# Making the next cross attention's values in the small stages before it, and keeping four expert weight buffers, in a four-layer perceiver on one core

## The edit

The values of layers 1, 2 and 3 get a tile and a weight buffer of their own that live throughout the kernel. Each layer's value weight is fetched behind the keys of the attention before. The 16 units of two key tiles each are made and copied in banks 6 and 7 during the stages between two cross attentions; what is left over is made in the layer norm of the cross attention itself. Layer 0 keeps its way. The columns of ones are written once at the start. Layer 2's experts have four weight buffers in place of six.

```diff
+        self.vp = sb("vp", [P, ST, VROW])
+        self.wv = sb("wv", [P, DT, D])
+        self.spare = Spare(self)
...
+class Spare:
+    UNITS = ST // 2
...
+    def take(self, n):
+        units = range(self.next, min(self.next + n, self.UNITS))
+        self.next = units.stop
+        return units
+
+    def make(self, pe, u):
+        nc, bank = self.core.nc, self.core.bank[6 + u % 2]
+        if u == 0:
+            pe.wait_ge(self.weights_in.sem, self.weights_in.count)
+        if u >= 2:
+            pe.wait_ge(*self.kept.reached(u - 1, since=self.since[1]))
+        for j in range(2):
+            at = (2 * u + j) * P
+            for k in range(DT):
+                last = nc.tensor.matmul(bank[:, j * D:(j + 1) * D], self.core.ctxT[:, k, at:at + P], self.core.wv[:, k, :],
+                                        start=k == 0, stop=k == DT - 1)
+        last.then_inc(*self.made.step())
+
+    def keep(self, act, u):
+        nc, bank = self.core.nc, self.core.bank[6 + u % 2]
+        act.wait_ge(*self.made.reached(u + 1, since=self.since[0]))
+        nc.scalar.copy(self.core.vp[:, 2 * u:2 * u + 2, 0:NH * VW].rearrange("p t (h w) -> p t h w", w=VW)[:, :, :, 0:HD],
+                       bank.rearrange("p (t h w) -> p t h w", t=2, w=HD)).then_inc(*self.kept.step())
...
 def layer0_attention
-        layer_norm(core, loading)
+        layer_norm(core, loading, spare=1)
...
+            core.spare.beside(block, core.spare.take(1))     # beside a VectorE memset
...
+                         ..., NH, w["own"], spare=2)         # queries_and_keys
 fp6_blocks
+            core.spare.beside(block, core.spare.take(10))
 layer0_ffn
+    layer_norm(core, spare=1)
 layer1_attention: layer norm 1, convolution 5, softmax 2, spectrum sum 2
 layer1_ffn: layer norm 1, top_two 2, gates: the rest
 layer2_attention: layer norm 2, queries_and_keys 1, dense_rows 1
 layer2_ffn: layer norm 2, softmax 1, 64 largest 5, places 2
...
-    return memory, ExpertWeights(core, sb, 1024, d["L2_ffn_w1"], None, d["L2_ffn_w2"], buffers=6)
+    return memory, ExpertWeights(core, sb, 1024, d["L2_ffn_w1"], None, d["L2_ffn_w2"], buffers=4)
...
 def cross
-        layer_norm(core)
+        layer_norm(core, spare=core.spare.UNITS)
...
-        vp = sb("vp", [P, ST, VROW])
-        values = Values(core, vp, w["v"], LATE)
+        vp = core.vp
+        values = Values(core, vp, w.get("v"), LATE if "v" in w else 0)
```

More of the change, by code:

```diff
@@ L30 @@
 BANK = 512
+LATER = ("L1_xattn", "L2_xattn", "L3_xattn")
+HD = 16
+VW = HD + 1
+VROW = 16 * VW + 32 - VW
 AREA = 2700
@@ L33 @@
 NH = 16
-HD = 16
 SLOTS = 6
@@ L107, in scratch, with __init__, fetch_weights, begin @@
                 self.nc.sbuf_tensor(self.nc.get_next_instruction_name() + name, shape, dt))
+class Spare:
+    UNITS = ST // 2
+    def __init__(self, core):
+        self.core, self.layer, self.next = core, -1, self.UNITS
+        self.made, self.kept, self.weights_in = (core.counter(x) for x in ("spare_made", "spare_kept", "spare_weights_in"))
+    def fetch_weights(self, sp):
+        sp.dma_start(self.core.wv[:], kxn(self.core.dram[LATER[self.layer + 1] + "_Wv"])).then_inc(*self.weights_in.step(16))
+    def begin(self):
+        self.layer += 1
+        if self.layer < len(LATER):
+            self.next, self.since = 0, (self.made.count, self.kept.count)
+    def take(self, n):
[19 more added lines that the diff above has]
+                       bank.rearrange("p (t h w) -> p t h w", t=2, w=HD)).then_inc(*self.kept.step())
+    def beside(self, block, units):
+        if units:
+            @block.tensor
+            def _(pe):
+                for u in units:
+                    self.make(pe, u)
+            @block.scalar
+            def _(act):
+                for u in units:
+                    self.keep(act, u)
 class Loading:
@@ L147, in take, with products @@
         return ap
-def products(core, n, emit, drain, banks=4, first=0):
+def products(core, n, emit, drain, banks=4, first=0, spare=0):
+    units = core.spare.take(spare)
+    behind = lambda i: units[len(units) * i // n:len(units) * (i + 1) // n]
     made, taken, taken2 = core.counter("made"), core.counter("taken"), core.counter("taken2")
@@ L167, in _ @@
                 emit(i, bank[i % banks]).then_inc(*made.step())
+                for u in behind(i):
+                    core.spare.make(pe, u)
         @block.vector
@@ L173, in _ @@
                 (drain[0] if both else drain)(i, bank[i % banks]).then_inc(*taken.step())
-        if both and n > 1:
+        if both and n > 1 or units:
             @block.scalar
             def _(act):
-                for i in range(1, n, 2):
-                    act.wait_ge(*made.reached(i + 1))
-                    drain[1](i, bank[i % banks]).then_inc(*taken2.step())
+                for i in range(n):
+                    if both and i % 2:
+                        act.wait_ge(*made.reached(i + 1))
+                        drain[1](i, bank[i % banks]).then_inc(*taken2.step())
+                    for u in behind(i):
+                        core.spare.keep(act, u)
 def to_columns(core, dst, src, features, rows=T):
@@ L194, in to_columns, with layer_norm @@
                                          lambda i, bank: nc.scalar.copy(dst[:, i, :], bank[:, 0:rows])))
-def layer_norm(core, *starting, later=False):
+def layer_norm(core, *starting, later=False, spare=0):
     nc, x, xn = core.nc, core.x, core.xn
     spread, rooted, normed, turned = (core.counter(x) for x in ("spread", "rooted", "normed", "turned"))
+    units = core.spare.take(spare)
     with core.scratch() as sb:
@@ L241, in _, with dense_rows @@
                 nc.scalar.activation(rstd[:], std[:], ACT.Sqrt).then_inc(*rooted.step())
+                for u in units:
+                    core.spare.keep(act, u)
                 act.wait_ge(*turned.reached(2))
                 nc.scalar.copy(core.xnT[:, 1, :], core.bank[1][:, 0:T])
-def dense_rows(core, dst, srcT, w, kt, n, bias=None, kp=P, residual=None, tiles=TT, width=BANK):
+def dense_rows(core, dst, srcT, w, kt, n, bias=None, kp=P, residual=None, tiles=TT, width=BANK, spare=0):
     nc = core.nc
@@ L272, in drain_act @@
         return nc.scalar.copy(dst[:, t, c * width:(c + 1) * width], bank[:, 0:width])
-    products(core, tiles * cuts, emit, drain_dve if residual is not None else (drain_dve, drain_act))
+    products(core, tiles * cuts, emit, drain_dve if residual is not None else (drain_dve, drain_act), spare=spare)
 def dense_columns(core, dst, w, srcT, kt, m, blocks, cols, bias=None, kp=P):
@@ L429, in _, with queries_and_keys @@
                         move(i - 3)
-def queries_and_keys(core, q, k, emit_q, emit_k, heads, own, bias=None):
+def queries_and_keys(core, q, k, emit_q, emit_k, heads, own, bias=None, spare=0):
     nc = core.nc
@@ L448, in put_k @@
         return nc.scalar.activation(k[:, b, :], bank[:, 0:T], ACT.Identity, bias=0.0 if bias is None else bias[1][:, b:b + 1])
-    products(core, 2 * heads // share, lambda i, bank: (emit_q, emit_k)[i % 2](i // 2, bank), (put_q, put_k))
+    products(core, 2 * heads // share, lambda i, bank: (emit_q, emit_k)[i % 2](i // 2, bank), (put_q, put_k), spare=spare)
 def columns_of(core, w, srcT, kp, kt, at=0):
@@ L857, in top_two @@
         with core.block() as block:
+            core.spare.beside(block, core.spare.take(2))
             @block.vector
@@ L889, in layer1_ffn @@
         weights = ExpertWeights(core, sb, F, d["L1_ffn_w1T"], d["L1_ffn_w3T"], d["L1_ffn_w2T"])
-        layer_norm(core, weights, later=True)
+        layer_norm(core, weights, later=True, spare=1)
         dense_rows(core, s, core.xnT, w["gate"], DT, E)
@@ L894, in layer1_ffn, with _ @@
         exped, ready = core.counter("exped"), core.counter("spread")
+        units = core.spare.take(core.spare.UNITS)
         with core.block() as block:
+            @block.tensor
+            def _(pe):
+                for u in units:
+                    core.spare.make(pe, u)
             @block.vector
@@ L924, in _ @@
             def _(act):
+                for u in units[:2]:
+                    core.spare.keep(act, u)
                 act.wait_ge(*ready.reached(1))
                 nc.scalar.activation(e[:], mag[:], ACT.Exp, scale=-1.0).then_inc(*exped.step())
+                for u in units[2:]:
+                    core.spare.keep(act, u)
         experts(core, gate, weights, ACT.Silu)
@@ L956, in layer2_ffn, with _ @@
         hot, gated = sb("hot", [P, TT, E, TAKE]), sb("gated", [P, TT, E, TAKE])
-        layer_norm(core)
+        layer_norm(core, spare=2)
         dense_rows(core, s, core.xnT, w["gate"], DT, E)
         exped, ready = core.counter("exped"), core.counter("spread")
+        units = core.spare.take(1)
         with core.block() as block:
+            @block.tensor
+            def _(pe):
+                for u in units:
+                    core.spare.make(pe, u)
             @block.vector
@@ L986, in layer2_ffn @@
```

(37 more changed lines are left out.)

9 lines of the change are left out of this document (4 added, 5 removed).

## What the kernel has to compute

```python
x = x + L0_xattn(layernorm(x), ctx, ...)   # x: 256 x 256, ctx: 4096 x 256
x = x + L0_attn(layernorm(x), ...)
x = x + L0_ffn(layernorm(x), ...)          # six-bit block rounding of x and of the weight
x = x + L1_xattn(layernorm(x), ctx, ...)
x = x + L1_attn(layernorm(x), ...)         # Fourier, convolution and block-causal attention
x = x + L1_ffn(layernorm(x), ...)          # 8 gated experts
x = x + L2_xattn(layernorm(x), ctx, ...)
x = x + L2_attn(layernorm(x), ...)
x = x + L2_ffn(layernorm(x), ...)          # 8 experts, each takes 64 rows
x = x + L3_xattn(layernorm(x), ctx, ...)   # softmax over the 32 largest scores
x = x + L3_attn(layernorm(x), ...)
x = x + L3_ffn(layernorm(x), ...)

def xattn(x, ctx):                         # 16 heads of 16
    q, k, v = x @ Wq, ctx @ Wk, ctx @ Wv   # v depends on ctx and Wv alone
    return softmax(scale * norm(q) @ norm(k).T) @ v @ Wo
```

## Where the time went without the edit

| | |
|---|---|
| median of three runs | 2213.94 us |
| the profiled execution, its span | 2218.21 us, 2216.4 us |
| TensorE products, busy | 1796.9 us (81%) |
| VectorE, busy | 1324.5 us (60%) |
| ScalarE, busy | 1006.1 us (45%) |
| GpSimd, busy | 266.7 us (12%) |
| value products (L1522), all four layers | 145.7 us in 512 records, 423 ns each |
| mean granted TensorE clock | 0.884 of full speed |

### One profiled run, no edit

One profiled execution on the slowest core, in us unless ns is written; L12 is line 12 of the kernel. 1 busy time (PEld: TensorE's weight loads), 2 busy tenths in 40 slices (PEclk: granted clock), 3 DMA queues, 4 the chain that ended last, 5 costly groups with the idle time before them and its releaser, 6 DMA issues. The chain is left out here.

```text
span 2216.4 us, 32661 instructions
## 1 busy us (share of the span) xinstructions
PE 1796.9 (81%) x11841; PEld 1057.7 (48%) x11884; DVE 1324.5 (60%) x3420; ACT 1006.1 (45%) x1539; POOL 266.7 (12%) x506
## 2 busy tenths in 40 slices
PE   4659998857489995499989999657689999956499
PEld 3534443536344444388754443324344444424388
DVE  4958885558578873422348886333478888627400
ACT  1426665414446671111245666212257777733232
POOL 2650000003320000000030000000212212200000
PEclk9879999778799995599989999678799999967599
DMA  4163320001452301154154220622622122000142
GB/s 129 50 139 62 70 46 11 11 19 32 123 98 58 71 3 48 52 201 157 45 148 84 58 58 1 212 88 84 145 41 44 30 44 44 1 3 1 65 164 81
DMA packets 97651, 156.38 MB, mean 71 GB/s; under 512 B 19669, under 2 KB 80936, under 8 KB 90859
## 3 DMA queue, kind: packets, MB, share of 16 engines
q1 hardware_dynamic: 96523, 150.28, 25.4%
q10 hardware_dynamic: 960, 3.93, 1.2%
HBM read 127.18 MB, written 27.00 MB: 70 GB/s over the span
## 5 line engine op out<-in xcount | busy, mean ns | idle before, releaser
L2366 DVE MAX8 I-17056cand<-psum 128x8 f32<-128x128 f32 x1024 | 233.2, 290 | 64.8 <-PE psum L2198 61.0
L1687 DVE TENSOR_REDUCE I-6512pm<-psum 128x1 f32<-128x512 f32 x256 | 172.3, 691 | 48.1 <-PE psum L1589 45.1
L1687 DVE TENSOR_REDUCE I-1128pm<-psum 128x1 f32<-128x512 f32 x256 | 172.4, 691 | 46.5 <-PE psum L1589 43.4
L1687 DVE TENSOR_REDUCE I-12258pm<-psum 128x1 f32<-128x512 f32 x256 | 172.3, 691 | 43.3 <-PE psum L1589 40.4
L1522 PE MATMUL psum<-area,ctxT 128*128 128x256 f32 x512 | 145.7, 423 | 36.8 <-PEq L98 35.3
L2282 ACT ACTIVATE I-17054penalty<-psum 128x1024 bf16<-128x1024 f32 x128 | 131.1, 1024 | 72.1 <-PE psum L2219 71.4
L1662 ACT ACTIVATE I-1126pT<-psum 128x1024 f32<-128x1024 f32 x128 | 131.0, 1024 | 62.6 <-PE psum L1612 62.1
L1662 ACT ACTIVATE I-12256pT<-psum 128x1024 f32<-128x1024 f32 x128 | 131.0, 1024 | 62.6 <-PE psum L1612 62.1
L1662 ACT ACTIVATE I-6510pT<-psum 128x1024 f32<-128x1024 f32 x128 | 131.0, 1024 | 62.6 <-PE psum L1612 62.1
L1522 PEld LDWEIGHTS psum<-area,ctxT 128*128 128x128 f32 x512 | 110.3, 218 | 70.5 <-issue 51.6
L2289 ACT ACTIVATE I-17055p<-psum 128x1024 f32<-128x1024 f32 x128 | 130.3, 1018 | 2.3 <-PE psum L2236 2.0
(11 more groups left out here) (649 smaller groups left out, 3316.8 us busy)
## 6 DMA issues: line engine op xcount, KB each, us to landing
I-15649up_w<-in_L_ffn_w SPq DMA_DIRECT2D x8, 1024.0 KB, 12.0
I-15650down_w<-in_L_ffn_w SPq DMA_DIRECT2D x8, 1024.0 KB, 12.4
I-30029up_w<-in_L_ffn_w SPq DMA_DIRECT2D x8, 1024.0 KB, 5.0
I-30030down_w<-in_L_ffn_w SPq DMA_DIRECT2D x8, 1024.0 KB, 7.5
I-10719up_w<-in_L_ffn_w1T SPq DMA_DIRECT2D x8, 896.0 KB, 4.7
I-10720gated_w<-in_L_ffn_w3T SPq DMA_DIRECT2D x8, 896.0 KB, 7.1
I-10721down_w<-in_L_ffn_w2T SPq DMA_DIRECT2D x8, 896.0 KB, 9.3
key_parts<-I-264part SPq DMA_DIRECT2D x48, 128.0 KB
```

What stands on the lines that cost most here:

```text
L1687: nc.vector.tensor_reduce(pm[:, h % 2, t, c:c + 1], core.bank[4 + r % 2], AX.X, ALU.max).then_inc(*topped.step())
L2366: last = nc.vector.max(ranks[:, c * IN_TILE + u, :], sets[:, u])
```

## Timing with the edit

The kernel needs nearly the same time, 0.35% less.

The changed kernel took 2211.73 us (median of 20 runs, 2199.16 to 2218.19); the kernel before took 2218.35 us beside it (20 runs, 2213.11 to 2225.86). The ratio is 0.9965 with a 95% interval of 0.9951 to 0.9979: 6.6 us by the medians. The profiled spans are 2211.3 and 2216.4 us, 5.1 us apart, and TensorE's mean granted clock is 0.888 instead of 0.884.

What follows compares the result with a forecast made beforehand. The prediction took TensorE to bound two of the three later cross attentions while projecting keys. Terms -19 - 8 - 11 + 27 + 10 made about -1 us; allowing for a warmer clock, it said 2209 us, range 2188 to 2231.

Steps and rivals of the forecast that it cites:

- The step that failed: Layers 2 and 3, key projection: without values, VectorE's pace cuts a step from 2.58 to about 2.0 us, saving 19 us.
- The values in the lead of the row products: Cross attentions: six values leaving the row products' lead, plus ones GpSimd no longer writes, save 8 us in all.
- The expert loads: Layer 2, four weight buffers: some 11 us back at attention's end; two expert loads in the open cost about 27 us.
- The units: 48 two-value units between cross attentions: about 25 us exposed, some 15 back through TensorE's earlier full clock, +10 us net.
- The strongest case for the other side: Units in product stages that TensorE bounds stay at half clock and give nothing back, making 2229 us.

## Review

### Why the prediction was right in its result, and where a step failed

The prediction put the kernel at 2209 us with a range of 2188 to 2231, some 5 us below the 2213.94 known then, as the small remainder of large terms of both signs. The kernel took 2211.73 us against 2218.35 beside it, 6.6 us faster (ratio 0.9965, 0.9951 to 0.9979). That the total came so near is in part luck: the values gave 6 us less than forecast, the buffers and the units cost some 10 us less, and the errors nearly cancel.

**The main cause.** Taking the values out of layer 2's and layer 3's cross attention gives more than the rest of the change costs. With the values of these two layers left out (their tile holds ones) and nothing else changed, the kernel was 15.9 us faster (ratio 0.9938, 0.9920 to 0.9956). With four expert buffers alone it was 8.5 us slower (1.0041, 1.0027 to 1.0055). The changed kernel without its 48 units was some 3 us below the changed kernel by the ratios (0.9950 against 0.9965, with overlapping intervals), and the stages put the units at 7.2 us. By medians and ratios the three make -15.9 + 8.5 + 3, about -4, and measured were -6.6. The values can be priced a second time, with four buffers in both kernels: without any units the kernel took 2204.95 us, with four buffers alone 2224.09, so values of layers 1 to 3 that are never made are worth 19.1 us there. They are thus worth 16 to 19 us. Stage by stage in the profiles, -20.5 for the two cross attentions, +9.3 for layer 2's attention and experts (both as in the kernel without units) and +7.2 for the units make -4.0, and the spans differ by -5.1. So the sign and the rough size are shown; the last few microseconds are not split further, as a stage with the same code moves by up to 3 us from one profile to the next.

**The step that failed: that VectorE would set the new pace of the projection, and give 19 us.** The direction was right. TensorE bound the step before, with 1.72 us for the keys and 0.86 for a value tile, and it was released: its key products now run back to back at some 1.75 us a step, and in layer 2 they are done 9 us before the last store of keys is issued. VectorE needs 1.8 us a step (0.69 + 0.43 + 0.69), not 2.0: the window that the prediction divided by 3.9 steps, 7.66 us of 10, held 4.2 of them. The first steps do go at 1.79 us. Then ScalarE, ahead of VectorE, waits for stores of keys. Rows of ScalarE's timeline in the changed kernel, with the idle time and its releaser in the brackets:

```profile
1118.29 0.69 ACT L1572 ACTIVATE I-11922full<-psum,area 128x512 f32<-128x512 f32 x1 [1.58 <-DMA key_parts<-I-11924part]
...
1120.30 0.69 ACT L1572 ACTIVATE I-11922full<-psum,area 128x512 f32<-128x512 f32 x1 [0.74 <-DMA key_parts<-I-11924part]
...
1122.30 0.69 ACT L1572 ACTIVATE I-11922full<-psum,area 128x512 f32<-128x512 f32 x1 [0.74 <-DMA key_parts<-I-11924part]
```

The steps are 2.0 us apart because a buffer is still being stored. Nine such waits make 8.0 us in layer 2's projection, while the stores move 190 GB/s at a DMA share of 0.54; before it was 160. At that rate the three stores of a step, 128 KB each, take 2.07 us (an estimate from these rows), which is the pace; at VectorE's 1.79 us a step they would have to move 220 GB/s. With a third of the stores issued from another engine they moved 191 GB/s, the waits were 8.2 us and the time the same (2210.29 us), so it isn't one queue's issuing. With the values left out and nothing else changed they moved 192 GB/s. What holds them at that rate isn't shown, and a deeper ring of buffers wasn't tried. And the projection doesn't end with the last issue: in layer 2 the attention block began 5.6 us after it, where it was 3.3 us before. The two projections became 6.7 and 8.3 us shorter (57.19 to 50.51, 57.74 to 49.42 us, from the start of the stage to its attention block), 15.0 and not 19. The predicted pace of 2.0 us a step was thus met by luck: it is the stores' and not VectorE's, and the longer tail wasn't counted.

**The values in the lead of the row products: 8 us expected, 6 measured, nearly all in layer 3.** From the attention block's start to the stage's end layer 1 changed by +0.15 us, layer 2 by -1.5, layer 3 by -4.8. In layer 3, before, values stood between the first row products, at half clock. The timeline of TensorE before:

```profile
1597.65 1.91 PE L1522 MATMUL psum<-area,ctxT 128*128 128x256 f32 x4
1599.36 1.06 PE L2198 MATMUL psum<-I-17052ks,I-17046qs 96*128 96x512 bf16 x2
1600.21 1.91 PE L1522 MATMUL psum<-area,ctxT 128*128 128x256 f32 x4
```

and after:

```profile
1596.97 0.61 PE L2311 MATMUL psum<-I-17026ks,I-17020qs 96*128 96x512 bf16 x1 [0.56 <-DVE I-17030cand L2480]
1597.76 0.61 PE L2311 MATMUL psum<-I-17026ks,I-17020qs 96*128 96x512 bf16 x1 [0.18 <-DVE I-17030cand L2480]
```

A value tile and the pair of row products behind it took 2.56 us of TensorE's time (1597.65 to 1600.21); a pair takes some 1.6 now, at VectorE's pace. In layer 2 the values had filled the wait for the queries and kept the clock up. TensorE now stands idle for 27 us, and from 1160 to 1170 its clock is 0.50 where it was 1.00. No price of that shows. The row products begin 12.4 us after the attention block's first load and no longer 14.1 (1153.47 after 1141.11, 1160.09 after 1146.03), which is where the 1.5 us come from, and VectorE takes the first 16 of them without a gap. TensorE before, and VectorE after:

```profile
1160.09 0.60 PE L1589 MATMUL psum<-I-12255ks,I-12254qs 96*128 96x512 bf16 x2
```

```profile
1154.12 11.04 DVE L1800 TENSOR_REDUCE I-12269pm<-psum 128x1 f32<-128x512 f32 x16 [20.47 <-PE psum L1701]
```

**The expert loads: +27 and -11 expected, +22 and -12 measured.** The mechanism was right: fewer buffers mean fewer bytes requested ahead of the experts, and two loads in the open. The wait at the end of layer 2's attention fell from 11.60 to 0.94 us, and that stage by 12.9 us with the buffers alone. The experts then wait 13.00 and 12.98 us for weights where they waited 4.34 once, and their stage is 21.9 us longer (23.2 with the buffers alone). These waits alone make 13.00 + 12.98 - 4.34 = 21.6 us. The 27 was too high because it took both loads as 13.8 us and a 6.55 us product behind each; those products took 5.29 and 5.09.

**The units: +10 expected (25 exposed, 15 back by the clock), 3 to 7 measured.** Ten of them take 17.50 us of TensorE under the six-bit rounding of layer 0's feed-forward and cost nothing there. They leave the clock at 1.00, and the products right behind the rounding take 1.06 us instead of 1.94. Before, and then after:

```profile
488.16 1.94 PE L190 MATMUL psum<-ident,I-5503y 128*128 128x128 f32 x8 [19.64 <-PEq L98]
```

```profile
485.98 1.06 PE L259 MATMUL psum<-ident,I-5545y 128*128 128x128 f32 x8 [1.44 <-PEq L104]
```

Four others stand in layer 0's attention, ahead of that: one in its layer norm, one beside a memset, two between its query and key products. The query and key products behind them got faster, and so did the value projection that follows. A pair of the former and the whole of the latter in TensorE's timeline, before and then after:

```profile
408.48 1.06 PE L457 MATMUL psum<-I-4499low,I-4497fck 65*128 65x256 f32 x2
410.27 7.17 PE L255 MATMUL psum<-I-4498fcv,I-4499low 65*128 65x512 f32 x8 [0.73 <-PEq L98]
```

```profile
409.41 0.59 PE L531 MATMUL psum<-I-4502low,I-4500fck 65*128 65x256 f32 x2
412.67 3.67 PE L329 MATMUL psum<-I-4501fcv,I-4502low 65*128 65x512 f32 x8 [0.93 <-PEq L104]
```

Layer 0's attention and feed-forward are 2.9 and 1.6 us faster with units than in the same kernel without them. The units in layer 1's attention (+5.3), layer 1's feed-forward (+2.5) and layer 2's attention (+3.7) are exposed. In layer 1's attention it can be read how: two units beside its last sum on VectorE take 6.45 us at a granted clock of 0.56, where without units TensorE waits 4.32 us for that sum. With the units, and then without:

```profile
909.30 6.45 PE L148 MATMUL psum<-wv,ctxT 128*128 128x256 f32 x16 [0.53 <-PEq L104]
```

```profile
911.85 1.89 PE L1493 MATMUL psum<-ident,I-9723Y 128*66 128x128 f32 x8 [4.32 <-PEq L104]
```

The other two stages weren't taken apart. The strongest case for the other side, that the units in stages which TensorE bounds stay at half clock and give nothing back, for 2229 us, didn't happen.

In the Trainium skill, the page *DMA: Bandwidth & Descriptors*, section "Issuing engines are not separate DMA queues", says that starting transfers from several engines saves only the sequencer's time, since all run on the same 16 DMA engines. The run with a second engine issuing agrees: 8.2 us of waits for stores against 8.0.

### What to carry to other kernels

When work is taken off the engine that sets a step's pace, list every other limit of that step before pricing the gain, the stores that free its buffers among them, and look at how the block's end depends on the last of them: here steps of 2.58 us became 2.0, not the 1.72 of the products that were left, and a tail of 3.3 us became 5.6. A change with two halves is best timed as two halves: the buffers cost 8.5 us and the values gave 16 to 19, and the whole showed 6.6 of it. Extra products are cheapest under another engine's long chain, where they also keep TensorE at its full 2.4 GHz for what follows; taken out of a wait, they leave the next products at 1.2 GHz, which here cost nothing that shows, since VectorE set the pace of these products.

### What the runs showed of the hardware that was not expected

- A long GpSimd memset held up a VectorE cast until it ended. In a kernel that filled the value tile with ones during the projection, a memset of 128 x 9184 floats ran from 1090.41 to 1098.16, and a cast of 128 x 256 beside it took 4.44 us and ended at 1098.30; without that memset it took 0.29 us. In the next layer the same cast took 4.45 us. VectorE's subtraction just ahead of the cast, beside the same memset, took its usual 0.43 us. Writing the same ones from ScalarE, later, left the kernel 15.9 us below the one before instead of 11.8 (the intervals overlap: 0.9920 to 0.9956, and 0.9933 to 0.9966; the stages, -8.0 and -12.4 us against -5.0 and -8.1, tell the two apart). In the Trainium skill, the page *SBUF — State Buffer*, section "SBUF: two separate sides", says that GpSimd and some of VectorE's instructions share a pair of ports under an exclusive lock, held for a whole instruction while the other blocks, and that one with two inputs in SBUF is held only by a GpSimd instruction that reads SBUF. The two ends, 0.14 us apart, agree, and so does the subtraction, as a memset reads nothing.
- Stores of keys at 128 KB each went at 190 to 192 GB/s once the values had left the projection, with DMA busy 0.54 of the time, from one issuing engine or from two, and ScalarE waited 8.0 to 8.2 us for them. The loads of the experts' weights moved 404 GB/s in the same kernel, at a DMA share of 1.06. What limits the stores wasn't tried.
- The same two products took 1.06 us at half clock and 0.59 us when value units had kept TensorE busy ahead of them, and a value projection 7.17 and 3.67 us. With four such units layer 0's attention became 2.9 us shorter than without them, although TensorE had more to do in it.
